# Causal self-attention in two float32r parts for pairs of heads, with the masks on VectorE and GpSimd

### Which function is being tuned?

```python
qkv = nx @ Wqkv + bqkv
q, k, v = jnp.split(qkv, 3, axis=-1)          # 16 heads of 8
scores = jnp.einsum('bqhd,bkhd->bhqk', q, k) / jnp.sqrt(jnp.float32(HEAD_DIM))
causal = jnp.tril(jnp.ones((S, S), bool))
scores = jnp.where(causal, scores, jnp.finfo(scores.dtype).min)
attn = jax.nn.softmax(scores, axis=-1)
out = jnp.einsum('bhqk,bkhd->bqhd', attn, v).reshape(B, S, D)
```

### What was edited?

Queries and keys of the self-attention become two float32r parts (the rounded value and its rest), as in the cross-attention: four products of eight rows, 32 rows, and three rows for the maxima, filled up to 64. Two heads lie one above the other in the 128 rows, and their matmuls go to the upper and lower 64 rows of PE. A max slot now holds a pair of heads, one in each bank, for one block of queries and 512 keys. The mask matmuls are gone. DVE reduces the open keys of both heads in one instruction and takes the diagonal block of each head with a fused add of the mask and maximum. On the exponentials GpSimd sets the masked part of a diagonal block to zero for all four heads at once, and the values wait for that. The constant rows are set by GpSimd instead of DMA, the rows of maxima are copied by one ACT and one DVE instruction of two banks each, and five of the "way" items take PSUM slots in turn with the max tiles.

```diff
 # the list of max tiles
+def slots2(half):
+    return [(qb, t, c) for qb in range(QB) for t in range(PAIRS) for c in range(half + 1)]
+def width2(half, qb, c):
+    return ((qb + 1) * P, True) if c == half else (QH, False)
...
 # GpSimd
+                c0, a = cols2(half, kt), ABASE2[u] + kt
+                pool.wait_ge(S["exp_done"], SBASE2[u] + HG * (kt + 1))
+                block = PR[:, a % STEP, :, c0:c0 + P]
+                pool.affine_select(block, block, [[0, HG], [1, P]], ALU.is_ge, 0.0, base=0, channel_multiplier=-1)\
+                    .then_inc(S["causal"], 1)
...
 # ACT, rows
-                    for h in range(HG - 1):
-                        act.activation(q2s[half][ROWS1:ROWS2, g * HG + h, :],
-                                       ps[32 * h:32 * h + PARTS, 2 * (n % 2), :], ACT.Copy)\
-                           .then_inc(S["shift2_rows"], 1)
+                    act.activation(q2s[half][TERMS:ROWS, PAIRS * g:PAIRS * (g + 1), :],
+                                   ps[TERMS:ROWS, 2 * (n % 2):2 * (n % 2) + 2, :], ACT.Copy).then_inc(S["shift2_rows"], 1)
...
 # DVE, max and rows
-                    tile = ps[:, bank:bank + 2, :].rearrange("p a n -> p (a n)")
-                    dve.tensor_reduce(C32[:, h, qb:qb + 1], tile[:, 0:w], AX.X, ALU.max, negate=True)\
-                       .then_inc(S["p1_free"], 1)
+                    open_keys = w - P * diagonal
+                    if open_keys:
+                        i = dve.tensor_reduce(PM2[:, 2 * pair:2 * pair + 2, qb, c], ps[:, bank:bank + 2, 0:open_keys], AX.X, ALU.max)
+                    if diagonal:
+                        for r in range(2):
+                            i = dve.tensor_tensor_reduce(masked[:, n % 2, r, :], ps[:, bank + r, open_keys:w], mask32[:, :], 1.0, -1e30,
+                                                         ALU.add, ALU.max, accum_out=PM2[:, 2 * pair + r, qb, 2:3])
+                    i.then_inc(S["p1_free"], 1)
...
-                        negated_maxima_parts(None)
+                        negated_maxima_parts(PM2[:, :, :, :])
...
-                    dve.tensor_copy(q2s[half][ROWS1:ROWS2, g * HG + 3, :],
-                                    ps[96:96 + PARTS, bank, :]).then_inc(S["p1_free"], 1)
+                    dve.tensor_copy(q2s[half][64 + TERMS:64 + ROWS, PAIRS * g:PAIRS * (g + 1), :],
+                                    ps[64 + TERMS:64 + ROWS, bank:bank + 2, :]).then_inc(S["p1_free"], 1)
...
 # PE, max
-                    for a in range(0, q0 + P, 512):
-                        w = min(512, q0 + P - a)
-                        pe.matmul(ps[:, bank + a // 512, 0:w], q2s[half][0:PROD, head, qb * P:(qb + 1) * P],
-                                  k2s[a // QH][0:PROD, head, 0:w], start=True, stop=True)
-                    pe.matmul(ps[:, bank + q0 // 512, q0 % 512:q0 % 512 + P], identb[:, :], maskq[:, :],
-                              start=False, stop=True, skip_group_check=True).then_inc(S["p1_ready"], 1)
+                    for r in (1, 0):
+                        row = slice(64 * r, 64 * r + 64)
+                        i = pe.matmul(ps[:, bank + r, 0:w], q2s[half][row, PAIRS * g + t, qb * P:(qb + 1) * P],
+                                      k2s[c][row, PAIRS * g + t, 0:w], start=True, stop=True, tile_position=(64 * r, 0))
+                    i.then_inc(S["p1_ready"], 1)
...
 # PE, score
-                    i = pe.matmul(ps[:, score_bank(n), c0:QH], k2s[kt // QB][0:ROWS2, g * HG + h, k0:k0 + P],
-                                  q2s[half][0:ROWS2, g * HG + h, c0:QH], start=True, stop=True)
-                    if kt >= half * QB:
-                        i = pe.matmul(ps[:, score_bank(n), c0:c0 + P], identb[:, :], maskk[:, :],
-                                      start=False, stop=True, skip_group_check=True)
+                    for r in range(2):
+                        n = SBASE2[u] + HG * kt + 2 * t + r
+                        pe.wait_ge(S["exp_done"], n - 2)
+                        row = slice(64 * r, 64 * r + 64)
+                        pe.matmul(ps[:, score_bank(n), c0:QH], k2s[kt // QB][row, PAIRS * g + t, k0:k0 + P],
+                                  q2s[half][row, PAIRS * g + t, c0:QH], start=True, stop=True, tile_position=(64 * r, 0))\
+                          .then_inc(S["s_ready"], 1)
...
 # PE, values
                     pe.wait_ge(S["exp_done"], SBASE2[u] + HG * (x + 1))
+                    if x >= half * QB:
+                        pe.wait_ge(S["causal"], QB * u + x - half * QB + 1)
```

More of the change, by code:

```diff
@@ L186 @@
 POST_PORTS = (0, 1, 3, 4, 6, 7)
+WAY_PORTS = (0, 1, 4, 5, 6)
 POST_AT = (1, 4, 7, 11, 14, 18, 23, 26)
@@ L233, in order2 @@
             items.append(("way", stage, 0))
+            if stage in WAY_PORTS:
+                now = max(now, slot[0]) + 900
             dve = max(dve, now) + way[stage][1]
+            if stage in WAY_PORTS:
+                slot = [slot[1], dve + HANDOVER]
             stage += 1
@@ L243, in order2 @@
             after = ready["parts", u] if w == "rows" else 0.0
-            if u == NG and w == "max" and t == 0:
+            if u == NG and w == "max" and t == (0, 0, 0):
                 after = way[-1][0] + staging
@@ L260, in order2 @@
             if w == "max":
[L261 to L265, removed]
+                w0, diagonal = width2(half, x[0], x[2])
+                now = start + 60 + pe(w0)
+                dve = max(dve, now + HANDOVER) + (vector(2 * (w0 - P * diagonal)) if w0 > P or not diagonal else 0) + 460 * diagonal
+                if x == slots2(half)[-1]:
+                    ready["parts", u] = dve + 1500
             if w == "rows":
                 now = start + pe(QH, 2)
-                dve = max(dve, now + HANDOVER) + vector(QH)
-                act = max(act, now + HANDOVER) + (HG - 1) * scalar(QH)
+                dve = max(dve, now + HANDOVER) + vector(2 * QH)
+                act = max(act, now + HANDOVER) + scalar(2 * QH)
                 ready["rows", u] = max(act, dve) + HANDOVER
@@ L284, in order2 @@
             if w == "score":
[L285 to L288, removed]
+                now = max(start, scores[1]) + 60 + pe(columns)
+                for _ in range(2):
+                    act = max(act, now + HANDOVER) + scalar(columns)
+                    scores = scores[1:] + [act + HANDOVER]
+                exps[u, x[0]] = act + HANDOVER + 900 * (x[0] >= half * QB)
             else:
@@ L298 @@
 ITEMS2 = order2()
-SLOTTED2 = [x for x in ITEMS2 if x[0] in ("max", "rows", "out") or x[0] == "post" and x[1] in POST_PORTS]
+SLOTTED2 = [x for x in ITEMS2 if x[0] in ("max", "rows", "out") or x[0] == "post" and x[1] in POST_PORTS
+            or x[0] == "way" and x[1] in WAY_PORTS]
 USE2 = {x: n for n, x in enumerate(SLOTTED2)}
@@ L336, in build @@
         assert SK + KRING * SPLIT * CW <= PAIRS * SK
+        Q20, K20, Q21, _, K21 = shared(("Q20", [P, H // 2, QH], F32R), ("K20", [P, H // 2, QH], F32R),
+                                       ("Q21", [P, H // 2, QH], F32R), ("between", [P, B1 - 3 * H * QH], BF16),
+                                       ("K21", [P, H // 2, QH], F32R))
+        q2s, k2s = (Q20, Q21), (K20, K21)
         flat = sb("flat", [P, FLAT], BF16)
-        q2s = [flat[:, a:a + H * QH].rearrange("r (h n) -> r h n", h=H) for a in (0, 2 * H * QH)]
-        k2s = [flat[:, a:a + H * QH].rearrange("r (h n) -> r h n", h=H) for a in (H * QH, B1)]
         w0 = B1 + H * QH
@@ L399, in split_place @@
         def split_place(half, k):
[L401 to L405, removed]
+            base = w0 if half else 2 * H * QH
+            a = base + 2 * k * (1 + SPLIT) * QH
+            return (flat[:, a:a + 2 * QH].bitcast(F32),
+                    flat[:, a + 2 * QH:a + 2 * (1 + SPLIT) * QH].bitcast(F32R).rearrange("p (j n) -> p j n", j=SPLIT))
         splits = [[split_place(half, k) for k in range(2)] for half in range(NHALF)]
@@ L431, in build @@
             ABASE2.append(ABASE2[-1] + kts2(u // NG))
+        ways = [{0: ((1,), S["ot_psum"], 1, S["ot_ready"], 1), 1: ((6,), S["y_ready"], 1, S["x_added"], 1),
+                 4: ((1,), S["nxt_psum"], 1, S["nxt_ready"], 1), 5: ((6, 1), S["qk_proj"], 1, S["qk_f32"], 1),
+                 6: ((0,), S["v2_proj"], 1, S["v2_out"], 1)}, {}]
+        for k in WAY_PORTS:
+            n = BASE1 + USE2["way", k, 0]
+            ways[1][k] = ((2 * (n % 2), 2 * (n % 2) + 1), S["p1_ready"], n + 1, S["p1_free"], n + 1)
         PORTS = [[], []]
@@ L546, in stage_half @@
                 for k, (t, parts) in enumerate((("q2", q2parts), ("k2", k2parts))):
-                    sp.wait_ge(S[t + "_p3"], half + 1)
-                    put(parts[:, :, n].rearrange("j p n -> p j n"), splits[half][k][2], S[t + "stored"])
+                    sp.wait_ge(S[t + "_l"], half + 1)
+                    put(parts[:, :, n].rearrange("j p n -> p j n"), splits[half][k][1].bitcast(F32), S[t + "stored"])
```

(81 more changed lines are left out.)

142 lines of the change are left out of this document (62 added, 80 removed).

### What did one profiled run look like?

How to read it: one execution, slowest core, us unless ns; L and a number is a source line. 1 busy time by engine, 2 the same in 40 slices (tenths; PEclk the granted TensorE clock), 3 DMA queues, 4 the chain that set the end, 5 groups by cost and what they waited for, 6 DMA issues and landing times.

```text
span 1550.1 us, 26997 instructions
## 1 busy us (share of the span) xinstructions
PE 1424.1 (92%) x11216; PEld 566.5 (37%) x11216; DVE 1226.4 (79%) x1438; ACT 1059.2 (68%) x1879; POOL 66.1 (4%) x80
## 2 busy tenths in 40 slices
PE   5678889999999999999999999999889688888999
PEld 3344333333333333333333333333222343333333
DVE  5899979999999999999999999996220767853433
ACT  1110578888888888888888888887888244675333
POOL 8000600000000000000000000000000000000000
PEclk7575799999999999999999999999999587999999
DMA  6131430000034000005200001000024170000000
GB/s 221 57 97 34 65 48 1 1 8 1 1 45 49 1 8 1 1 2 65 29 1 8 1 2 23 1 1 1 1 38 55 36 157 10 0 1 1 1 0 14
DMA packets 25112, 42.34 MB, mean 27 GB/s; under 512 B 4382, under 2 KB 16646, under 8 KB 24350
## 3 DMA queue, kind: packets, MB, share of 16 engines
q1 hardware_dynamic: 24526, 39.83, 13.1%
q10 hardware_dynamic: 464, 0.79, 0.2%
HBM read 30.90 MB, written 9.70 MB: 26 GB/s over the span
## 4 chain that ended last, share of the span: by engine, by line
DVE 50%; PE 42%; ACT 4%; issue 3%; DMA 1%; ACTq 0%; SPq 0%; DVEq 0%
DVE PM L932 43%; PE ps L1140 11%; PE ps L1105 8%; PE ps L1094 4%; PE ps L1456 4%; PE ps L1425 3%; DVE C L1039 3%; ACT PR L689 2%; PE ps L1414 2%; PE ps L1381 2%; PE ps L1118 2%; PE ps L1400 2%; ACT flat L748 1%; PE ps L1224 1%; ACT PR L632 1%
## 5 line engine op out<-in xcount | busy, mean ns | idle before, releaser
L932 DVE TENSOR_REDUCE PM<-ps 128x2 f32<-128x1024 f32 (+1 forms) x832 | 971.4, 1184 | 42.4 <-PE ps L1094 37.1
L632 ACT ACTIVATE PR<-ps 128x512 f32<-128x512 f32 (+3 forms) x1592 | 841.8, 583 | 186.2 <-PE ps L1105 104.8
L1094 PE MATMUL ps<-KS,QU 64*128 64x512 f32 (+1 forms) x1664 | 576.2, 471 | 35.4 <-DVE PM L932 23.6
L1105 PE MATMUL ps<-QU,KS 64*128 64x512 f32 x1400 | 514.1, 447 | 0.0
L1140 PE MATMUL ps<-PR,Vf 128*32 128x256 f32 (+1 forms) x6000 | 508.2, 409 | 2.9 <-issue 2.5
L1105 PEld LDWEIGHTS ps<-QU,KS 64*128 64x128 f32 x1400 | 212.1, 186 | 291.0 <-ACT PR L632 272.0
L1094 PEld LDWEIGHTS ps<-KS,QU 64*128 64x128 f32 x1664 | 234.8, 197 | 80.1 <-DVE PM L932 46.2
L1140 PEld LDWEIGHTS ps<-PR,Vf 128*32 128x32 f32 x6000 | 120.5, 108 | 262.9 <-issue 146.3
L1039 DVE TENSOR_REDUCE C<-ps 128x1 f32<-128x128 f32 (+7 forms) x128 | 91.8, 753 | 29.4 <-PE ps L1383 28.1
L689 ACT ACTIVATE PR<-ps 128x1024 f32<-128x1024 f32 x100 | 95.0, 1024 | 13.7 <-PE ps L1118 13.7
L760 ACT ACTIVATE PR<-ps,b1c 128x512 f32<-128x512 f32 x64 | 43.9, 687 | 82.4 <-PE ps L1425 82.4
(11 more groups left out here) (159 smaller groups left out, 632.7 us busy)
## 6 DMA issues: line engine op xcount, KB each, us to landing
KS<-kparts SPq DMA_DIRECT2D x24, 400.2 KB
kparts<-K SPq DMA_DIRECT2D x12, 512.0 KB, 3.2
ctxT<-in_ctxT SPq DMA_DIRECT2D x12, 256.0 KB, 4.7
KS<-kparts SPq DMA_DIRECT2D x96, 32.0 KB
flat<-q2parts SPq DMA_DIRECT2D x18, 128.0 KB
flat<-k2parts SPq DMA_DIRECT2D x18, 128.0 KB
flat<-in_fc1T SPq DMA_DIRECT2D x1, 2048.0 KB
flat<-in_fc2T SPq DMA_DIRECT2D x1, 2048.0 KB
```

Of the source, the lines that this page charges most:

```text
L632: act.activation(dst, src, ACT.Exp).then_inc(S["exp_done"], 1)
L932: dve.tensor_reduce(PM[:, 2 * t:2 * t + 2, qb, i], ps[:, bank:bank + 2, 0:cwidth(i)], AX.X, ALU.max)\
L1094: return pe.matmul(ps[:, use_bank(n) + r, 0:cwidth(i)], QU[row, u % 3, t, qb * P:(qb + 1) * P], keys[g % 2][row, t, i * CW:i * CW + cwidth ...
L1105: pe.matmul(ps[:, score_bank(n), :], keys[(u // NHALF) % 2][row, t, kt * P:(kt + 1) * P], QU[row, u % 3, t, :], start=True, stop=True, til ...
```

### What were the times without the change?

| quantity | before |
|---|---|
| device time, median of 3 (range) | 1548.96 us (1544.17 to 1553.92) |
| profiled execution: its own time; its span | 1551.91 us; 1550.1 us |
| PE busy | 1424.1 us (92%) |
| DVE busy | 1226.4 us (79%) |
| ACT busy | 1059.2 us (68%) |
| POOL busy | 66.1 us (4%) |
| mean granted TensorE clock | 0.929 |

### Did it help?

The edit cost 2.0% of the run time.

With the change the kernel took 1581.49 us (median of 4 runs, 1576.05 to 1592.92), before it 1551.44 us (1544.17 to 1555.71): 1.0195 times as long, 95% interval 1.0153 to 1.0238. The profiled execution took 1592.92 us, the longest of the four.

The account below looks back on a forecast made before the run. Limits in turn: TensorE at a 0.59 clock, VectorE, then a run-out of some 30 us. First half 10 us shorter, second half's maxima 9 longer, run-out 11 shorter: 12 off, 1537 us; expected 1515 to 1562 us.

Parts of the forecast that it names:

- First half 10 us shorter: Self-attention's first query half, TensorE at a 0.59 clock: 10 us shorter through fewer slots, no masks and shorter row copies.
- about half of their 59 us of records: 192 mask matmuls removed, 31.2 and 28.0 us of TensorE records: about half counted as real time, mostly in the first half.
- VectorE gains about 20 us: Maxima, double row copies and joining of partial maxima add about 20 us of VectorE work, 12 in the second half.
- second half's maxima take 9 us longer: Second query half, carried by VectorE: maxima 9 us longer, since part of 12 us added work fills VectorE's gaps.
- estimate of 300 for a fused operation: Each diagonal block's maxima become two VectorE operations of 128 columns, an estimated 300 ns each.
- Run-out 11 us shorter: Last units from 1380 us, some 30 us with little VectorE work: 11 us shorter, TensorE keeping scores closer behind.
- It ends slower if the selection delays each key tile by over a microsecond: GpSimd selection between exponentials and values delays 32 key tiles, unhidden: about 1575 us; chance of a slower kernel 0.17.

### Why was the prediction wrong?

It forecast 1537 us, 12 us less than the time before; the kernel took 1581.5 us, 30 us more (1.0195 times, 1.0153 to 1.0238).

The main cause: TensorE runs the self-attention at a lower clock. The mean granted clock of the runs went from 0.929 to 0.898; in the profiled executions, of which the one after was the longest of four, it went from 0.85 to 0.59 over the self-attention. From 1420 to 1440 us it was 0.50, and a key tile of the last unit took 4.12 us. That the clock costs the time is shown by one run: with an all-zero matmul put ahead of two of TensorE's waits, so with more work and nothing else changed, the clock came to 0.920, the key tile took 2.66 us and the kernel 1565.2 us, 1.0088 times the time before. That is 16 of the 30 us.

What holds the clock down is shown only in part. TensorE's waits for ACT ahead of the scores went from 17 (5.9 us) to 43 (17.4 us), and to 20 (9.6 us) where they were filled. Leaving the GpSimd selection out also gave 16 us (1565.9 us, 1.0070, clock 0.907), and leaving it out with the waits filled no more than either alone (1.0069). So the selection accounts for about half of the loss or somewhat more, and most of that is gone where the waits are filled. But it isn't a plain wait: one selection takes 635 ns, the trace shows TensorE waiting for it once, for 0.6 us, and without it the waits for ACT stayed (42, 19.6 us) and the clock in the run-out was still low, 0.62. How it acts stays open.

The Trainium skill ("TensorE: Matmul & The Clock Gate", section "HAM oscillation — how this bites in real kernels") describes a matmul kernel in which TensorE waits for DMA between its bursts of matmuls and begins each new burst at the lower clock. This trace agrees in part: after the waits in the diagonal key tiles at 1414 to 1417 us the clock is 0.50, and with the waits filled it is 1.00 in the same part of the kernel. But the waits here are for ACT and GpSimd and none of the three is longer than 1.10 us, and with the mask matmuls put back the clock stayed at 0.51 over 60 us in which TensorE's records leave no wait (59.85 us busy). So waits alone don't explain it.

The step that failed: the sum held the clock fixed in each stretch and priced only the work that was removed or added, and it put the selection at nothing, named only as a way to be slower. In their place the runs showed the clock moving with each of these changes. Point by point:

- "First half 10 us shorter, from removed masks and shorter row copies." The mask matmuls were counted as about half of their 59 us of records (and as 192; the trace has 128 of each kind, 256). With the masks alone taken out of the old kernel the time stayed (1.0009, 0.9978 to 1.0039), the clock fell from 0.929 to 0.914, and the stretch up to the fifth unit's rows took 107.3 us instead of 100.4. Work taken from an engine at a low clock was counted as time saved, and it wasn't. With the whole change this stretch came out 11 us longer in the profiled execution.
- "VectorE gains about 20 us, so the second half's maxima take 9 us longer." The durations were right: 284 ns against an estimate of 300 for a fused operation, and 113 us in the maxima's groups (71.1 for the reductions, 31.4 and 10.6 for the fused operation and its accumulator) against 110. But the path wasn't there. With a plain reduction over all keys in place of the fused ones, and no selection, the kernel took 1.0117 times the time before, no less than without the selection alone. The stretch of these maxima grew by 26 us, with VectorE idle for 32 of 103 us.
- "Run-out 11 us shorter, since TensorE keeps the scores closer behind." It came out 4 us longer, at a clock of 0.56 from 1413 to 1449 us. At the full clock, with the waits filled and the selection in place, it is 26.3 us, 5 less than before: a part of the forecast gain was there, and the clock took it.
- "It ends slower if the selection delays each key tile by over a microsecond: 1575 us." The selection does cost time, and the number was near, but by luck: the condition didn't hold, since TensorE waited for the selection once, for 0.6 us, and half of the loss lies elsewhere.

What stays open: about 0.7%, 11 us, is left when the selection is gone or the waits are filled. The fused maxima aren't it. In the profiled execution with the waits filled and no selection, what is left lies in the second half's maxima: 93.6 us against 76.0, of which the time between the row copies of the fifth and the sixth unit makes 10.6 (40.2 against 29.6). That the matmuls of a pair of heads stand together, so that TensorE stops at a score bank's wait, is a rival that isn't ruled out. Giving the fourth score of a key tile to TensorE behind the values, so that it does not stand at that wait, gave 1.0143 (1.0089 to 1.0198), a gain that its interval doesn't separate from the kernel after. Idle matmuls ahead of the maxima as well lost time (1582.4 us). One argument, not shown: a line through the 45 runs of the kernel before falls by 9.0 us for each 0.01 of clock, and carried on from their 0.921 to 0.938 down to 0.898 it gives 1580 us, which is the time after; the rest may be the clock too.

### What carries over to other kernels?

Before matmuls are counted as saved time, read the granted clock of the stretch they leave: here 256 matmuls fewer saved nothing (1.0009) while the clock fell with them, and at the lower clock matmuls that nobody had touched went from 647 to 942 ns. A step moved to an engine that sits between two TensorE steps can't be priced by its own duration or its engine's idle share: the selection took 635 ns, made TensorE wait once, and leaving it out gave 16 us. Filling TensorE's waits with idle matmuls is a cheap way to find out how much of a loss is the clock.

### What was not expected of the hardware?

- TensorE's records can fill a stretch with the clock still at its lower level: 59.85 of 60 us at 0.51 in the kernel after with the mask matmuls put back, 18.40 of 20 us at 0.50 in the run-out after the change.
- A 128-row bfloat16 matmul between the 64-row float32r matmuls of two heads ends their overlap: 0.73 us for each head and its mask at the lower clock (256 columns), against 0.63 us for three scores without masks. With 256 masks, half of them between the scores of two heads, the kernel took 52 us more by the medians (1581.5 to 1633.2 us), the masks' own time included.
- The same instructions take different times as the clock differs: the four runs after the change went from 1576.05 us at a mean clock of 0.900 to 1592.92 us at 0.883.
